# Another placing of transposes, gate pieces, copies and normalisation over the 64 steps of a batch

**Profile.** One profiled execution on the slowest core, in us unless ns is written; L12 is line 12 of the kernel. 1 busy time (PEld: TensorE's weight loads), 2 busy tenths in 40 slices (PEclk: granted clock), 3 DMA queues, 4 the chain that ended last, 5 costly groups with the idle time before them and its releaser, 6 DMA issues. The chain is left out here.

```text
span 1211.0 us, 19906 instructions
## 1 busy us (share of the span) xinstructions
PE 981.6 (81%) x6603; PEld 606.7 (50%) x6610; DVE 853.7 (70%) x1712; ACT 681.1 (56%) x1161; POOL 292.8 (24%) x304
## 2 busy tenths in 40 slices
PE   1799999994574776789989899899898998998870
PEld 0687888873232454434435545455454454554550
DVE  5578888887699587678766856767568676672217
ACT  4355655553686783056646656566466565665323
POOL 3114444444332443440001101101011020110224
PEclk9999999998798798779979989899799998998996
DMA  6633333330101044312212211121122121200004
GB/s 210 197 111 110 109 109 109 107 93 4 35 26 36 10 137 136 96 48 66 65 34 65 60 39 53 46 57 44 42 55 63 37 62 37 65 2 1 1 1 143
DMA packets 76428, 82.35 MB, mean 68 GB/s; under 512 B 41152, under 2 KB 55360, under 8 KB 76352
## 3 DMA queue, kind: packets, MB, share of 16 engines
q1 hardware_dynamic: 74608, 79.20, 22.3%
q10 hardware_dynamic: 1744, 2.16, 0.6%
HBM read 54.34 MB, written 26.48 MB: 67 GB/s over the span
## 5 line engine op out<-in xcount | busy, mean ns | idle before, releaser
L1573 DVE TENSOR_REDUCE heads_minus_max<-banks 128x1 f32<-128x512 f32 x512 | 345.8, 689 | 168.5 <-PE banks L1733 164.4
L1485 ACT ACTIVATE heads_prob<-banks 128x512 f32<-128x512 f32 x512 | 300.9, 598 | 250.1 <-PE banks L1724 248.6
L1745 PE MATMUL banks<-heads_prob,heads_values 128*32 128x512 f32 x1024 | 146.4, 646 | 0.0
L1733 PE MATMUL banks<-k_stack,q_stack 48*128 48x512 f32 x256 | 120.3, 481 | 10.1 <-DMA heads_values<-v_scratch 9.5
L1733 PE MATMUL banks<-heads_k_stack,heads_q_stack 48*128 48x512 f32 x256 | 113.7, 458 | 5.5 <-DVE heads_minus_max L1573 5.3
L1724 PE MATMUL banks<-heads_q_stack,heads_k_stack 50*128 50x512 f32 x256 | 116.1, 472 | 0.7 <-ACT heads_prob L1485 0.7
L1724 PE MATMUL banks<-q_stack,k_stack 50*128 50x512 f32 x256 | 109.9, 448 | 4.2 <-ACT heads_prob L1485 4.1
L1702 PE MATMUL banks<-heads_x_parts,weights 64*128 64x512 f32 x576 | 91.6, 422 | 17.9 <-DVE heads_x_parts L1542 8.2
L1653 POOL TENSOR_TENSOR heads_gate_i<-heads_gate_i,heads_gate_g 128x1024 f32<-128x1024 f32 x8 | 19.3, 2409 | 345.7 <-ACT heads_gate_g L1516 345.7
L1724 PEld LDWEIGHTS banks<-heads_q_stack,heads_k_stack 50*128 50x128 f32 x256 | 48.9, 198 | 77.4 <-ACT heads_prob L1485 51.6
L1724 PEld LDWEIGHTS banks<-q_stack,k_stack 50*128 50x128 f32 x256 | 47.2, 188 | 76.5 <-ACT heads_prob L1485 61.8
(11 more groups left out here) (250 smaller groups left out, 1940.7 us busy)
## 6 DMA issues: line engine op xcount, KB each, us to landing
mask_in<-in_mask SPq DMA_DIRECT2D x8, 1024.0 KB, 5.4
k_scratch<-attend_k SPq DMA_DIRECT2D x64, 128.0 KB
q_scratch<-h SPq DMA_DIRECT2D x32, 256.0 KB
v_scratch<-attend_v SPq DMA_DIRECT2D x32, 168.0 KB, 6.2
heads_values<-v_scratch SPq DMA_DIRECT2D x32, 168.0 KB
ctx_in<-in_ctxT SPq DMA_DIRECT2D x8, 512.0 KB, 6.1
x<-in_x SPq DMA_DIRECT2D x8, 512.0 KB, 5.9
k_stack<-k_scratch SPq DMA_DIRECT2D x32, 128.0 KB
```

Source lines behind the costliest of these rows:

```text
L1485: nc.scalar.activation(prob[:, kc % 2, head, :], s2[st % 2], ACT.Exp, scale=0.25).then_inc(s["exp_done"], 1)
L1573: nc.vector.tensor_reduce(minus_max[:, tile, head:head + 1], s1[st % 2], AX_X, ALU.max, negate=True).then_inc(s["max_done"], 1)
L1733: nc.tensor.matmul(s1[st % 2], q_st[g][at, slot, tile * P:(tile + 1) * P], k_st[g][at, slot, :], start=True, stop=True).then_inc(s["s1_ful ...
L1745: last = nc.tensor.matmul(out_bank[32 * j:32 * j + 32, :], values[:, g, kc, VW * j:VW * j + 32], prob[:, kc % 2, j, :], start=(kc == 0), s ...
```

**Timings so far.**

| | before |
| --- | --- |
| time, median of 3 (lowest to highest) | 1215.49 us (1209.16 to 1217.65) |
| the profiled execution's own time | 1212.85 us |
| span of the profiled execution | 1211.0 us |
| PE busy | 981.6 us (81%) |
| VectorE (DVE) busy | 853.7 us (70%) |
| ScalarE (ACT) busy | 681.1 us (56%) |
| GpSimd (POOL) busy | 292.8 us (24%) |
| mean granted TensorE clock | 0.925 of full speed |

**Reference program.**

```python
Q = _split_heads(query @ W_q.T + b_q)          # 16 heads of 16
K = _split_heads(key @ W_k.T + b_k)
V = _split_heads(value @ W_v.T + b_v)
probs = jax.nn.softmax(jnp.einsum('bhqd,bhkd->bhqk', Q, K) / jnp.sqrt(jnp.float32(D_K)), axis=-1)
attn = jnp.einsum('bhqk,bhkd->bhqd', probs, V).transpose(0, 2, 1, 3).reshape(B, S, D_MODEL)
x = x + attn @ W_o.T + b_o                     # then, on xt = _layernorm(x):
...
def step(c, xt):                               # one step for each batch
    ft = jax.nn.sigmoid(xt @ wf.T + c @ uf.T + bf)
    it = jax.nn.sigmoid(xt @ wi.T + c @ ui.T + bi)
    gt = jnp.tanh(xt @ wc.T + c @ uc.T + bc)
    c = ft * c + it * gt
    return (c, None)
c_final, _ = lax.scan(step, c0, x)
h = jnp.tanh(jnp.einsum('tbi,oi->tbo', x, wo) + c_final @ uo.T + bo)
```

**Change tried.** The tables get other numbers; no operation is added or dropped. T3, M1, A1, T0, T1, A0, T2, M2, M4 and X1 move by one to four steps. The normalisation comes one step earlier, as do the taking of O's second half, of both halves of g and H, and the copy of the attention output. The constant state is made in step 56 of batch 0 rather than step 8. Pieces of O, H, i, g and f move by up to three steps.

```diff
-SHARED = {6: ("T3", 1), 8: ("M1", 0), 11: ("A1", 1), 22: ("M2", 0), 30: ("T0", 0), 34: ("X0", 1), 36: ("X1", 1),
-          40: ("M3", 0), 43: ("T1", 0), 47: ("A0", 0), 52: ("T2", 0), 55: ("M4", 0)}
-PIECES = {"O": ((1, 18), (1, 19), (1, 20), (1, 23)),
-          "H": ((2, 27), (2, 28), (2, 30), (2, 31)),
-          "i": ((1, 39), (1, 40), (1, 42), (1, 44), (1, 46), (1, 48), (1, 50), (1, 51)),
-          "g": ((1, 54), (1, 56), (1, 58), (1, 59), (1, 60), (1, 62), (1, 63), (2, 0)),
-          "f": ((2, 3), (2, 4), (2, 7), (2, 10), (2, 12), (2, 14))}
+SHARED = {4: ('T3', 1), 7: ('M1', 0), 10: ('A1', 1), 23: ('M2', 0), 28: ('T0', 0), 34: ('X0', 1), 37: ('X1', 1), 40: ('M3', 0), 47: ('T1', 0), 50: ('A0', 0), 53: ('T2', 0), 56: ('M4', 0)}
+PIECES = {'O': ((1, 18), (1, 20), (1, 23), (1, 24),), 'H': ((2, 27), (2, 29), (2, 30), (2, 31),), 'i': ((1, 40), (1, 42), (1, 44), (1, 47), (1, 48), (1, 50), (1, 51), (1, 52),), 'g': ((1, 54), (1, 55), (1, 57), (1, 59), (1, 60), (1, 61), (1, 63), (2, 0),), 'f': ((2, 3), (2, 4), (2, 7), (2, 10), (2, 11), (2, 14),)}
-TAKE_LONG = {52: ("i", 0, 1), 53: ("i", 1, 1), 1: ("g", 0, 2), 2: ("g", 1, 2), 15: ("f", 0, 2), 16: ("f", 1, 2),
-             32: ("H", 0, 2), 33: ("H", 1, 2)}
+TAKE_LONG = {52: ('i', 0, 1), 53: ('i', 1, 1), 0: ('g', 0, 2), 1: ('g', 1, 2), 15: ('f', 0, 2), 16: ('f', 1, 2), 31: ('H', 0, 2), 32: ('H', 1, 2)}
-OUT_AT = 3
+OUT_AT = 2
+PRODUCT_AT = 2
+CONST_AT = 56
+AGGREGATE = 28
+RSTD_AT = 28
-ADD = (24, 26)
-STATS, AGGREGATE, RSTD_AT, NORM = (27, 28), 29, 30, (32, 33)
-PRODUCT_AT = 3
-CUT_ACT, CUT_POOL = (20, 24), (20, 24)
-CONST_AT = 8
+ADD = (24, 25)
+STATS = (26, 27)
+NORM = (31, 32)
+CUT_ACT = (21, 25)
+CUT_POOL = (22, 29)
```

More of the change, by code:

```diff
@@ L1309 @@
 LEAD = 30
-SHARED = {6: ("T3", 1), 8: ("M1", 0), 11: ("A1", 1), 22: ("M2", 0), 30: ("T0", 0), 34: ("X0", 1), 36: ("X1", 1),
-          40: ("M3", 0), 43: ("T1", 0), 47: ("A0", 0), 52: ("T2", 0), 55: ("M4", 0)}
-PIECES = {"O": ((1, 18), (1, 19), (1, 20), (1, 23)),
[4 rows of a table removed]
+SHARED = {4: ('T3', 1), 7: ('M1', 0), 10: ('A1', 1), 23: ('M2', 0), 28: ('T0', 0), 34: ('X0', 1), 37: ('X1', 1), 40: ('M3', 0), 47: ('T1', 0), 50: ('A0', 0), 53: ('T2', 0), 56: ('M4', 0)}
+PIECES = {'O': ((1, 18), (1, 20), (1, 23), (1, 24),), 'H': ((2, 27), (2, 29), (2, 30), (2, 31),), 'i': ((1, 40), (1, 42), (1, 44), (1, 47), (1, 48), (1, 50), (1, 51), (1, 52),), 'g': ((1, 54), (1, 55), (1, 57), (1, 59), (1, 60), (1, 61), (1, 63), (2, 0),), 'f': ((2, 3), (2, 4), (2, 7), (2, 10), (2, 11), (2, 14),)}
 PIECE_AT = {st: (job, n, delta) for job, at in PIECES.items() for n, (delta, st) in enumerate(at)}
-TAKE_LONG = {52: ("i", 0, 1), 53: ("i", 1, 1), 1: ("g", 0, 2), 2: ("g", 1, 2), 15: ("f", 0, 2), 16: ("f", 1, 2),
-             32: ("H", 0, 2), 33: ("H", 1, 2)}
+TAKE_LONG = {52: ('i', 0, 1), 53: ('i', 1, 1), 0: ('g', 0, 2), 1: ('g', 1, 2), 15: ('f', 0, 2), 16: ('f', 1, 2), 31: ('H', 0, 2), 32: ('H', 1, 2)}
 BURST = 1
-OUT_AT = 3
-SPLIT = (1, 17, 33, 49)
-ADD = (24, 26)
-STATS, AGGREGATE, RSTD_AT, NORM = (27, 28), 29, 30, (32, 33)
-FORGET, UPDATE = (17, 21), (19, 23)
-PRODUCT_AT = 3
-CUT_ACT, CUT_POOL = (20, 24), (20, 24)
-CONST_AT = 8
-END = 33
+OUT_AT = 2
+PRODUCT_AT = 2
+CONST_AT = 56
+END = 33
+AGGREGATE = 28
+RSTD_AT = 28
+SPLIT = (1, 17, 33, 49)
+ADD = (24, 25)
+STATS = (26, 27)
+NORM = (31, 32)
+FORGET = (17, 21)
+UPDATE = (19, 23)
+CUT_ACT = (21, 25)
+CUT_POOL = (22, 29)
 def timeline():
```

**Effect.** Run time went down by 4.1%.

The changed kernel takes 1162.18 us, the median of four runs (1158.39 to 1174.71), beside 1215.12 us for the kernel before, now the median of four runs (1209.16 to 1217.65): a ratio of 0.9589 with a 95% interval of 0.9503 to 0.9675. That is 53 us less, where 20 us had been forecast, and outside the forecast range.

What follows compares the result with a forecast made beforehand. The prediction took TensorE to set the pace: four waits, 12.0 us in each 200 us, make 35 us over the steps, of which 20 us was expected to remain, giving 1196 us, range 1179 to 1217 us.

Steps and rivals of the forecast that it cites:

- TensorE sets the pace, and no work is added or dropped: In 800 to 1000 us TensorE is busy 91.31 and 91.39 us of each 100; time comes only from its idle time.
- Four waits of TensorE go: X1 in step 36 4.1 us, X0 in 34 3.4, f in 3 3.1, H in 27 1.4: 12.0 us in 200 us.
- The wait for X1's taking stays: The wait of i for X1, 2.2 us in 200 us, stays, since X1, its taking and i's first piece move by one.
- The price of that idle time is its own length, 35 us at most: Over eight batches, some 590 us of steps, removing 12.0 of each 200 us makes 35 us.
- Takes in the very step of their last piece hand back some 15 us: Taking g, H and O so makes ScalarE and VectorE wait, returning part as later scores; 20 of 35 us expected to remain.
- All other moves are worth nothing: Only the four waits were aimed at, 12.0 us in 200 us; the prediction gave the other moves no gain.
- Held-back exponentials and maxima could cost 48 us and end near 1229 us: Rival: takes delay what the next scores need, about 1.5 us at four places in eight batches; slower by over 1%: 0.10.

Runs made afterwards that it cites:

- the cluster around X0 and X1: Kernel before with only X1 moved to step 37, i's first two pieces to 40 and 41, normalisation to 31 and 32: 1197.43 us.

**Why the time fell by 53 us and the prediction said 20.**

The main cause is idle time of TensorE in fixed steps of every batch, and the clock that fell behind it. Between the first and the last of VectorE's maxima the changed kernel takes 46.2 us less: TensorE is idle 29.9 us less (26.2 instead of 56.1 us), and busy 16.3 us less for the same multiplications, at a granted clock of 0.97 instead of 0.93. With the four waits around X0, X1, the first piece of f and the first piece of H moved away, and all else as before, the kernel took 1181.4 us, 35.7 us less. The transposes' new places on top, with the copy of the attention output a step earlier, took it to 1164.3 us. The whole change took 1162.2 us, no difference that can be told from that. Put back alone in the changed kernel, the cluster around X0 and X1 costs 29.7 us (1191.8 us).

Point by point:

- TensorE sets the pace, and no work is added or dropped: right. It was busy some 91 us of each 100 and is busy 97.25 and 96.10 us now; of the 46.9 us between the profiled spans 46.2 lie between the first and the last maximum.
- Four waits of TensorE go (X1 for its bank, X0 for the normalisation, f for g's banks, H for the add): right. In 540 to 1120 us they took 15.1 + 11.9 + 6.2 + 4.2 = 37.4 us before; in the changed kernel the first is gone, and of the others one each is left, of 2.1, 0.4 and 1.4 us, all behind the last maximum. The rows of before:

```profile
PE banks L1770 <- DVE heads_x_parts L1542: 15.1, 7, 2.4
PE banks L1770 <- DVE heads_xn L1617: 11.9, 7, 1.7
PE banks L1702 <- DVE heads_x_parts L1542: 6.5, 6, 1.1
PE banks L1702 <- ACT heads_gate_g L1516: 6.2, 6, 1.0
PE banks L1724 <- ACT heads_prob L1485: 4.3, 13, 0.4
PE banks L1702 <- DVE x L1598: 4.2, 6, 0.7
PE banks L1760 <- DVE heads_attn L1548: 2.6, 7, 1.0
PE banks L1764 <- ACT heads_out_t L1492: 2.5, 7, 0.6
PE banks L1733 <- DVE heads_minus_max L1573: 0.8, 5, 0.2
```

- The wait for X1's taking stays: right in size, though it changed its owner. The first piece of i waited 6.5 us for it; now the M transpose in step 40 waits 4.9 us, and the piece once, 1.6 us, behind the last maximum.
- The price of that idle time is its own length, 35 us at most: this step failed. It left the clock out. The granted clock fell to 0.50 behind these waits in the kernel before, and the 0.91 and 0.97 stood in the very rows that were read for the busy time. With throw-away products in the idle time and every wait kept, the clock stayed at 1.00 from 600 to 1000 us and the kernel took 1196.2 us instead of 1215.9 us. So about 20 us were lost to half rate, a sum that no row of waits holds. The Trainium skill, "TensorE: Matmul & The Clock Gate", section "A second HAM failure mode: psum-queue depth-cycling", says that frequent short idling between groups of products makes the clock swing between its two rates, so that throughput is lost; the trace agrees, since the clock fell with no wait longer than 2.4 us. The Trainium skill, the same page, section "Terms", puts the penalty at the throttled time times one half. By its rule the clock of 0.93 over 400 us, 56 us at half rate, costs an estimated 28 us in these 400 us; the filled kernel got back 15.5 us over all 600 us of steps (600.0 to 584.5 us). The measurement decides: part of the half-rate time had TensorE waiting anyway (in one stretch of 4 us at 0.50 it was busy 2.92 us), and the throw-away products take time themselves.
- Takes in the very step of their last piece hand back some 15 us: this step failed in size and in cause. TensorE's waits for the exponential and the maximum rose from 4.3 and 0.8 to 9.6 and 3.2 us, so 7.7 us came back, half of the forecast. But with all these takes moved and only the cluster around X0 and X1 put back they are 5.9 and 0.6 us, 1.4 us more than before. With the cluster alone moved, and no take, they are 7.9 and 3.6 us, 6.4 us more. So most of what came back came with the moves of X1 and the normalisation:

```profile
PE banks L1719 <- ACT heads_prob L1480: 9.6, 25, 0.6
...
PE banks L1728 <- DVE heads_minus_max L1568: 3.2, 7, 0.6
...
PE banks L1719 <- ACT heads_prob L1480: 5.9, 18, 0.5
PE banks L1728 <- DVE heads_minus_max L1568: 0.6, 1, 0.6
...
PE banks L1724 <- ACT heads_prob L1485: 7.9, 21, 0.7
...
PE banks L1733 <- DVE heads_minus_max L1573: 3.6, 12, 0.4
```

  These are rows of 540 to 1120 us, of the changed kernel, of the one with the cluster put back, and of the one with the cluster alone moved.
- All other moves are worth nothing: this step failed too. The transposes T waited 2.5 us for the copy of the attention output, and the M transposes 2.6 us for the bank; both are gone. With these transposes moved, the kernel with the four waits gone went from 1181.4 to 1164.3 us. The two waits account for 5.1 us of those 17. In their traces, 8.6 us apart between the first and the last maximum, TensorE is idle 3.4 us and busy 5.2 us less; which move brings the shorter busy time isn't shown.
- Held-back exponentials and maxima could cost 48 us and end near 1229 us: it didn't happen. These waits stayed short, 0.6 us at the longest.

Put in the prediction's own terms: idle time was to fall by 20 us and fell by 29.9 us, because less was handed back and the waits of the transposes went as well; and the 16.3 us of shorter busy time stood in no term. That the forecast had the right sign rests on the four waits, which were read rightly; the rest of the gain was not foreseen.

What stays open: why the new places of the product pieces, with the old places of the transposes, made the kernel 17 us slower (1198.5 against 1181.4 us), while in the changed kernel they do no harm. A lower clock (0.96 against 0.98) can account for at most 11 us of that. Open too is why the clock still falls in most batches, for a shorter time, with all four waits gone (0.96 on the mean between the first and the last maximum).

**What to carry to other kernels.**

Where TensorE sets the pace, read the granted clock beside the busy share in windows of a few microseconds, and see what stood ahead of every fall: here some 5 us of idle time in each batch (1.71, 2.15 and 1.08 us) cost some 2.5 us more behind it (19.7 us over eight batches). To find that price, fill the idle time with throw-away products and leave the waits alone; one such run tells the clock's share from the waits'. In a fixed timeline list every wait that comes once a batch, the small ones too. Move entries as a set: with the four waits gone, moving the pieces without the transposes lost 17 us, and moving both lost nothing against the transposes alone (1162.2 and 1164.3 us).

**What the hardware showed that was not expected.**

The clock went to half rate once in each batch although TensorE's longest single wait there was 2.4 us: it was busy 1.94 and 2.20 us in two windows of 4 us in a row, and 0.50 was granted from about 697 us on. With the idle time filled and busy times of 3.27, 2.78 and 3.28 us in the same places the clock stayed at 1.00. Yet the busy share doesn't tell the two cases apart: with only the cluster around X0 and X1 moved TensorE was busy 4.00 and 3.29 us in the two windows from 688 to 696 us, none of its waits there was over 0.44 us, and the clock went to 0.50 at 695 us all the same. Work that nothing reads, 2.7 us of it in the batch at 694 us (0.96, 1.10 and 0.62 us), made the kernel 1.9% faster. And taking away two other waits, of the first piece of f and of H (6.2 and 4.2 us in 540 to 1120 us), left the clock no better while the cluster at X stayed (0.92), and saved 9.4 us.
